# Position product through DRAM: two quarters per transfer, sixteen quarters ahead

## The diff under test

A write takes two quarters at once (1 MB, with the 128 columns behind the tile in the second one), issued when the second quarter of the pair is copied; a read takes two quarters too, into two neighbouring slots of the ring. A row of such a transfer has 8192 bytes instead of 4096. The first pair of a tile is read after both pairs of the tile have landed, the second after itself. In each second step SyncE first issues the read of the pair that began five quarters ago, then the write of the pair just made. There is one semaphore per pair for writes and for ring slots; ScalarE waits for a pair's write before it overwrites either quarter. The position product is made 16 quarters ahead instead of 12.

```diff
--- before.py
+++ after.py
@@ -1965,7 +1965,7 @@
     per_head = tiles * QT
     RING = 12
     AHEAD = 6
-    POS = 12
+    POS = 16
     W = seq + P
     LEAD = POS // QT
     VW = 2 * HD + 1
@@ -2001,8 +2001,8 @@
         k_in = [m.sem(f"k_in{p}") for p in range(2)]
         v_in = [m.sem(f"v_in{p}") for p in range(2)]
         p_in = [m.sem(f"p_in{p}") for p in range(2)]
-        g_out = [m.sem(f"g_out{c}") for c in range(QT)]
-        pos_in = [m.sem(f"pos_in{s}") for s in range(RING)]
+        g_out = [m.sem(f"g_out{c}") for c in range(QT // 2)]
+        pos_in = [m.sem(f"pos_in{s}") for s in range(RING // 2)]
         placed, g_copied = m.sem("placed"), m.sem("g_copied")
         scored, added, maxed, exped = m.sem("scored"), m.sem("added"), m.sem("maxed"), m.sem("exped")
         turned, hi_made, lo_half, weighed = m.sem("turned"), m.sem("hi_made"), m.sem("lo_half"), m.sem("weighed")
@@ -2085,23 +2085,25 @@
                     load_value(g, i - 13)
 
             def write_g(n):
+
                 t, c = n // QT, n % QT
-                wide = CH + (P if c == QT - 1 else 0)
+                first, wide = (c - 1) * CH, 2 * CH + (P if c == QT - 1 else 0)
                 sp.wait_ge(g_copied, n + 1)
                 if c == QT - 1:
                     sp.wait_ge(tail_made, t + 1)
                 if n >= 4 * QT:
                     sp.wait_ge(added, n - 4 * QT + 1)
-                sp.dma_start(g_tab[t % 4, :, c * CH:c * CH + wide], g_sb[:, c * CH:c * CH + wide]).then_inc(g_out[c], 16)
+                sp.dma_start(g_tab[t % 4, :, first:first + wide], g_sb[:, first:first + wide]).then_inc(g_out[c // 2], 16)
 
             def read_pos(n):
+
                 t, c = n // QT, n % QT
-                sp.wait_ge(g_out[c], 16 * (t + 1))
-                if c < QT - 1:
-                    sp.wait_ge(g_out[c + 1], 16 * (t + 1))
-                if n >= RING:
-                    sp.wait_ge(turned, n - RING + 1)
-                sp.dma_start(s_sb[:, n % RING], skewed(g_tab, t % 4, c * CH, CH)).then_inc(pos_in[n % RING], 16)
+                for half in range(c // 2, QT // 2):
+                    sp.wait_ge(g_out[half], 16 * (t + 1))
+                if n + 1 >= RING:
+                    sp.wait_ge(turned, n + 2 - RING)
+                sp.dma_start(s_sb[:, n % RING:n % RING + 2].rearrange("p r c -> p (r c)"), skewed(g_tab, t % 4, c * CH, 2 * CH)
+                             ).then_inc(pos_in[n % RING // 2], 16)
 
             sp.dma_start(id_sb[:], identity).then_inc(const_in, 16)
             for part in range(2):
@@ -2110,14 +2112,11 @@
                                  p_tab[part, 0, 0:HD, ahead.done:seq]).then_inc(p_in[0], 16)
             for i in range(8, 15):
                 load_piece(0, i)
-            for n in range(N + 3):
-                last = n % QT == QT - 1
-                if n >= 3 and last:
-                    read_pos(n - 3)
-                if n < N:
+            for n in range(N + 5):
+                if n % 2 and n >= 5:
+                    read_pos(n - 5)
+                if n % 2 and n < N:
                     write_g(n)
-                if n >= 3 and not last:
-                    read_pos(n - 3)
                 slot = n - POS
                 g, at = slot // per_head + 1, slot % per_head
                 if slot >= 0 and at % 7 == 1 and at // 7 < 16 and at > 7 and g < heads:
@@ -2249,7 +2248,7 @@
             def add_max(n):
                 t, c = n // QT, n % QT
                 dve.wait_ge(scored, n + 1)
-                dve.wait_ge(pos_in[n % RING], 16 * (n // RING + 1))
+                dve.wait_ge(pos_in[n % RING // 2], 16 * (n // RING + 1))
                 if c:
                     dve.wait_ge(added, n)
                 nc.vector.tensor_tensor_reduce(out=s_sb[:, n % RING], in0=s_ps[:], in1=s_sb[:, n % RING], scale=1.0,
@@ -2312,7 +2311,7 @@
                 t, c = n // QT, n % QT
                 act.wait_ge(placed, n + 1)
                 if t >= 1:
-                    act.wait_ge(g_out[c], 16 * t)
+                    act.wait_ge(g_out[c // 2], 16 * t)
                 nc.scalar.activation(g_sb[:, c * CH:(c + 1) * CH], g_ps[:], ACT.Copy).then_inc(g_copied, 1)
 
             def high_part(n):
@@ -2348,7 +2347,7 @@
             def tail(j):
                 pool.wait_ge(o_copied, j + 1)
                 if j >= 1:
-                    pool.wait_ge(g_out[QT - 1], 16 * j)
+                    pool.wait_ge(g_out[QT // 2 - 1], 16 * j)
                 nc.gpsimd.tensor_copy(g_sb[:, seq:W], o_all[:, (j + LEAD) % 2, VW:VW + P]).then_inc(tail_made, 1)
 
             for j in range(LEAD):
```

## The program it belongs to

```python
def rel_shift(pos_score):
    B, H, S, _ = pos_score.shape
    padded = jnp.pad(pos_score, ((0, 0), (0, 0), (0, 0), (1, 0)))
    padded = padded.reshape(B, H, S + 1, S)
    return padded[:, :, 1:].reshape(B, H, S, S)
...
content_score = jnp.einsum('bshd,bthd->bhst', q + u_bias, k)
pos_score = jnp.einsum('bshd,thd->bhst', q + v_bias, p)
pos_score = rel_shift(pos_score)
score = (content_score + pos_score) / np.sqrt(D)
attn = jax.nn.softmax(score, axis=-1)
ctx = jnp.einsum('bhst,bthd->bshd', attn, v).reshape(B, S, D)
```

## Baseline

| | |
|---|---|
| median of 3 runs | 4861.64 us (4843.07 to 4865.16) |
| the profiled execution | 4855.66 us, its span 4853.8 us |
| busy share of the span | TensorE 90%, VectorE 80%, ScalarE 79%, GpSimd 15% |
| position reads, 1024 of 512 KB | 6.1 us from issue to landing (median) |
| position writes, 768 of 512 KB and 256 of 576 KB | 5.3 and 5.8 us |

### Its profile

One profiled execution on the slowest core, in us unless ns is written; L12 is line 12 of the kernel. 1 busy time (PEld: TensorE's weight loads), 2 busy tenths in 40 slices (PEclk: granted clock), 3 DMA queues, 4 the chain that ended last, 5 costly groups with the idle time before them and its releaser, 6 DMA issues. The chain is left out here.

```text
span 4853.8 us, 128518 instructions
## 1 busy us (share of the span) xinstructions
PE 4387.0 (90%) x50568; PEld 2864.8 (59%) x50568; DVE 3879.0 (80%) x7472; ACT 3818.5 (79%) x4807; POOL 737.7 (15%) x996
## 2 busy tenths in 40 slices
PE   7889797869999999999999999999999999979996
PEld 4467565535556556656655665655565566656674
DVE  7689754858888888888888888888888888867676
ACT  3377553649999989999999999999999999964542
POOL 3255432530000000000000000000000000012120
PEclk9999999989999999999999999999999999989998
DMA  6787433789999999999999999999999999961112
GB/s 186 208 197 181 110 104 98 252 268 346 359 366 356 348 352 365 352 347 364 353 363 365 358 355 354 363 356 360 365 350 356 358 359 349 351 212 45 42 35 69
DMA packets 521375, 1368.60 MB, mean 282 GB/s; under 512 B 54080, under 2 KB 238528, under 8 KB 515968
## 3 DMA queue, kind: packets, MB, share of 16 engines
q1 hardware_dynamic: 494016, 1320.13, 77.4%
q0 software_dynamic: 18112, 32.56, 2.6%
q10 hardware_dynamic: 8704, 8.39, 0.9%
HBM read 707.53 MB, written 653.33 MB: 280 GB/s over the span
## 5 line engine op out<-in xcount | busy, mean ns | idle before, releaser
L2270 DVE TENSOR_TENSOR f_lo<-f_t_ps,f_hi 128x512 f16<-128x512 f32 x2048 | 1318.4, 686 | 330.0 <-ACT f_hi L2325 320.8
L2316 ACT ACTIVATE f_g<-f_g_ps 128x1024 f32<-128x1024 f32 x1024 | 1049.8, 1025 | 242.5 <-PE f_g_ps L2162 224.5
L2332 ACT ACTIVATE f_s<-f_s,f_neg_max 128x1024 f32<-128x1024 f32 x1024 | 1178.5, 1151 | 13.1 <-DVE f_neg_max L2262 12.6
L2325 ACT ACTIVATE f_hi<-f_t_ps 128x1024 f16<-128x1024 f32 x1024 | 1043.7, 1019 | 9.7 <-PE f_t_ps L2211 9.7
L2255 DVE CUSTOM_DVE_ANT_0 f_s<-f_s_ps,f_s,f_run_max 128x1024 f32<-128x1024 f32 x768 | 980.6, 1277 | 85.4 <-issue 74.4
L2211 PEld LDWEIGHTS f_t_ps<-f_id,f_s 64*128 64x128 f32 x16384 | 669.0, 139 | 247.9 <-issue 174.1
L2191 PE MATMUL f_s_ps<-f_k,f_qc 128*128 128x512 f16 x2048 | 622.5, 386 | 181.1 <-DVE f_run_max L2255 156.1
L2211 PE MATMUL f_t_ps<-f_id,f_s 64*128 64x64 f32 x16384 | 708.8, 225 | 9.4 <-DVE f_lo L2270 5.0
L2223 PE MATMUL f_o_ps<-f_v,f_hi 128*128 128x129 f16 x8192 | 664.4, 223 | 0.0
L2155 PE MATMUL f_g_ps<-first_p,first_qv 128*128 128x512 f16 (+1 forms) x2240 | 620.1, 366 | 27.8 <-DMA first_p<-p_tab 19.8
L2223 PEld LDWEIGHTS f_o_ps<-f_v,f_hi 128*128 128x128 f16 x8192 | 482.5, 98 | 69.4
(11 more groups left out here) (231 smaller groups left out, 5962.7 us busy)
## 6 DMA issues: line engine op xcount, KB each, us to landing
f_s<-g_tab SPq DMA_DIRECT2D x1024, 512.0 KB, 6.1
g_tab<-f_g SPq DMA_DIRECT2D x768, 512.0 KB, 5.3
g_tab<-f_g SPq DMA_DIRECT2D x256, 576.0 KB, 5.8
qk_t<-qkv_qk_o SPq DMA_DIRECT2D x32, 512.0 KB
q_tab<-tab_qo SPq DMA_DIRECT2D x16, 1024.0 KB, 5.1
win_q<-qk_t POOLq DMA_DIRECT2D x60, 256.0 KB, 7.8
win_v<-v_strips SPq DMA_DIRECT2D x64, 224.0 KB
v_strips<-qkv_v_o SPq DMA_DIRECT2D x128, 88.0 KB
```

Source lines behind the costliest of these rows:

```text
L2270: nc.vector.tensor_tensor(by_half(lo_sb[:, n % 2])[:, half], t_ps[:, bank], by_half(hi_sb[:, n % 2])[:, half], ALU.subtract).then_inc(lo_h ...
L2316: nc.scalar.activation(g_sb[:, c * CH:(c + 1) * CH], g_ps[:], ACT.Copy).then_inc(g_copied, 1)
L2325: nc.scalar.activation(by_half(hi_sb[:, n % 2]), t_ps[:, first:second + 1:second - first], ACT.Copy).then_inc(hi_made, 1)
L2332: nc.scalar.activation(s_sb[:, n % RING], s_sb[:, n % RING], ACT.Exp, bias=neg_max[:, t % 2:t % 2 + 1], scale=sc).then_inc(exped, 1)
```

## Forecast, written ahead of the run

Bound by the DMA queue, with compute engines almost as full: 11.7 us transfer plus 1 to 2 exposed, against 12.7 per tile; over 256 tiles most likely about 110 us more, plus about 10 lead-in: 4980 us, between 4760 and 5140.

## On the chip

Run time went up by 14.1%.

The changed kernel takes 5544.6 us (median of four runs, 5541.1 to 5545.45) against 4861.0 us before: a ratio of 1.1411, with a 95% interval of 1.1388 to 1.1433. That is 683.6 us more. The profiled execution has a span of 5543.4 us.

The account below looks back on a forecast made before the run.

Parts of the forecast that it names:

- The direction and the mechanism: SyncE's issue order: a tile's first read waits for the last write, emptying the queue once per tile; slower, chance 0.56.
- The transfer term: DMA transfers of one tile: 8 KB rows estimated near 385 GB/s, so 11.7 us per tile.
- The exposed term: DMA queue empty once per tile: of about 2 us write latency, 1 to 2 us per tile exposed.
- The lead: Positions made 16 ahead: room for the longer transfers, with about 10 us added by the longer lead-in.
- The other side: Attention loop: rows well above 400 GB/s, gap hidden, TensorE alone bounds; saves 100 to 150 us, 4740; faster 0.31.

## Afterwards

### Why the prediction was right in direction and wrong in size

**The direction and the mechanism were right.** The prediction had said that the new order empties the DMA queue once per tile, since a tile's first read waits for the write issued just before it and the next write is queued behind that read. This is the main cause of the slowdown. With the write merely issued ahead of the read, and the pair transfers, the 8192-byte rows and the lead of 16 all kept, the kernel took 4835.07 us instead of 5544.6, half a per cent faster than before the change (ratio 0.9952, interval 0.994 to 0.9965). In the changed kernel SyncE stood still 561.4 us of 1000 at that read, once per tile; with the two issues exchanged it was 49.3. The length of the rows is not the cause: with every transfer split into two of 4096-byte rows, and the order left as changed, the kernel took 5546.72 us (one run).

The Trainium skill (DMA: Bandwidth & Descriptors, section "Anatomy of one DMA") puts a fixed cost of about 2 us on a DMA of the software path, most of it the confirmation that the last byte has landed, and says that a wait on a semaphore is done by the issuing sequencer before dispatch. The trace fits the first, on a hardware queue: the engines are idle for 2.43 us per tile, which it does not split into the landing of the write and the start of the next read. It agrees on the second: a write whose data were ready by 2540.02 went out at 2542.97, just after the read before it had been let go at 2542.55.

**The size failed in two terms of the sum, the exposed stop above all.** It ran: 11.7 us of transfer plus 1 to 2 us of exposed latency, 12.7 to 13.7 us per tile. Measured were 12.95 plus 2.43, 15.4 us (84.2% and 15.8% of a tile), so +2.7 us over each of 256 tiles instead of a most likely +0.4. This put 5544.6 us outside the range of 4760 to 5140.

- The transfer term. The prediction drew 385 GB/s for 8 KB rows from rows of 1 and 4 KB. With the queue kept full by the exchanged order the long rows did reach 379 GB/s, 12.0 us of a tile. In the changed kernel the same rows made 351 when busy, and rows of half that length in the same order 352. The queue's rate depended on how it was fed, not on the rows alone: right after an empty stretch the busy engines moved little (61 GB/s at a share of 0.53 in the first 2 us, where 351 GB/s would have made 186). The error was to take the rate from the length of the rows alone.
- The exposed term. Of about 2 us of latency, the prediction let other transfers cover up to half. None did as a rule: between the last write of a tile and the read that waits for it the program seldom has anything else to issue, and in a tile of the trace it issued nothing for 9.9 us. Measured were 2.43 us, more than all of that latency.

The division between the two goes by the busy share of the engines, so the slow refill counts as transfer. Counted against the 12.0 us that the same transfers needed in a queue kept full, the transfer term was only 0.3 us short and the stop with its refill cost about 3.4 us per tile (15.4 less 12.0, an estimate), where 1 to 2 had been allowed.

Nothing absorbed the loss. The lead of 16 was in the changed kernel and did not: the issues themselves go round at 15.4 us per tile, and a lead would only shift such a round (this is argued; no run made the lead longer in this order). Half a tile more of row buffer did not either: 5534.78 us (one run), although the four transfers of a tile then went out within 2.1 us. In that run SyncE's other stop of each tile, until GpSimd has copied the 128 columns behind it, fell from 263.3 to 0.2 us of 1000, so it is not the cause either. That ScalarE waits for landed writes, 190.0 us of 1000, is therefore where the loss is paid, not where it arises.

**The lead left room, but its price had the wrong sign.** The prediction gave it room for longer transfers and about 10 us of cost. Alone, on the kernel before, the lead of 16 took away the 28.4 us per millisecond that VectorE's addition had waited, which the prediction took for late positions though the profile names no releaser, and gave 4827.1 us (ratio 0.9932, interval 0.9907 to 0.9957): a net gain of 33 us.

**The other side was priced too high.** The prediction thought 100 to 150 us to be had if long rows ran fast and the gap hid. With the gap gone, the changed kernel with its two issues exchanged came out 25 us under the kernel before (4859.64 us beside it), and the kernel before with the lead of 16 alone 33 us under it. A tile of the first takes 12.5 us, with TensorE busy 954 us of 1000, so that little waiting was left to save. Pair transfers brought nothing beyond the lead: 4835.07 us with both and the exchanged order, 4827.1 us with the lead alone. The Trainium skill (DMA: Bandwidth & Descriptors, section "Bandwidth") advises batches of 1 MiB or more for 75% of peak or better. Here the rate when busy did rise, from 362 GB/s in 512 KB transfers to 379 in those of 1 MB, but the loop was no longer waiting for it.

What stays open is why the engines move so little in the first 2 us after an empty stretch; no run isolated it.

### What to carry to other kernels

When transfers are made larger and fewer, look at each wait on the issuing queue and ask which transfer it waits for: if it is the last one issued, the queue runs dry once per round, as it did here with transfers of 1 MB and of 512 KB alike, and that costs the latency plus a slow refill. Issue whatever is ready ahead of whatever has to wait; here this one exchange of two statements was worth 710 us. A share of the DMA queue that falls while bytes per round stay the same is the sign of it; half a tile more of buffer did not repair it while the order of issues stood.

### What was not expected of the hardware

- The rate of busy DMA engines depended on continuity, and on row length only where the queue stayed full: 351 and 352 GB/s with rows of 8192 and 4096 bytes in a queue that empties, 379 and 362 in one that does not (the last two also differ in the order of issues). Single stretches went higher: 425 GB/s from 2535 to 2538 us of the changed kernel, when by the median landing times only writes were left in the queue.
- TensorE's granted clock fell with the stalls: in the changed kernel it averaged 0.94 from 2000 to 3000 us against 0.99 before. From 2538 to 2542 us it stood at 0.60 and 0.55, right after a stretch in which TensorE was busy 1.20 us of 3.00; that is near the lower of its two levels, 1.2 of 2.4 GHz. It did not set the time: with half a tile more of row buffer the clock fell just so (0.65 and 0.50 from 2532 to 2536 us), while SyncE's issues and the landings filled the 15.7 us of the round and SyncE waited only 10.6 us of 1000 for ScalarE and 0.2 for GpSimd.
